# Scores and mixing products of a talking-heads attention as 64 by 64 pieces, with the keys in two halves

**Profile.** The page is one execution under the profiler, slowest core; times in us unless marked ns, Lnnn a source line. Parts: engine busy times, 40 slices in busy tenths (PEclk is TensorE's granted clock), DMA queues, the critical chain, the costliest instruction groups (busy, mean ns, idle before and its releaser), DMA issues. The chain is left out here.

```text
span 4688.7 us, 141401 instructions
## 1 busy us (share of the span) xinstructions
PE 4554.5 (97%) x58206; PEld 3744.1 (80%) x58206; DVE 2549.3 (54%) x7440; ACT 2183.1 (47%) x5035; POOL 1671.0 (36%) x2777
## 2 busy tenths in 40 slices
PE   6999998999889999999999999999999999999998
PEld 4666665776678888888888888888888888899998
DVE  5667886666555555455555555555555544442333
ACT  3443443555545554554455455445545544212443
POOL 1103335777633333333333333333333333001555
PEclk8999999999999999999999999999999999999999
DMA  4112110000000000000000000000000000232333
GB/s 109 23 30 48 38 31 7 1 2 1 1 14 2 13 13 2 20 13 13 3 13 13 2 13 13 7 8 13 13 2 13 13 3 17 74 90 66 65 65 56
DMA packets 122476, 110.77 MB, mean 24 GB/s; under 512 B 63975, under 2 KB 110396, under 8 KB 121844
## 3 DMA queue, kind: packets, MB, share of 16 engines
q1 hardware_dynamic: 94447, 66.34, 6.1%
q0 software_dynamic: 16768, 23.59, 2.9%
q10 hardware_dynamic: 10628, 11.80, 1.1%
HBM read 59.76 MB, written 41.48 MB: 22 GB/s over the span
## 5 line engine op out<-in xcount | busy, mean ns | idle before, releaser
L1937 POOL TENSOR_TENSOR th_qg<-th_qT,w_th_th 128x180 f32<-128x180 f32 x1760 | 846.3, 503 | 1617.1 <-PE PS L2231 1607.5
L2231 PE MATMUL PS<-th_kT,th_qg 64*125 64x274 f32 x10560 | 1420.5, 400 | 0.0
L2130 ACT ACTIVATE th_P<-PS 110x600 f32<-110x600 f32 x880 | 647.0, 735 | 1119.1 <-PE PS L2218 1119.1
L2048 DVE TENSOR_REDUCE th_nmx<-PS 125x1 f32<-125x548 f32 x880 | 641.0, 728 | 902.8 <-PE PS L2231 902.8
L2218 PEld LDWEIGHTS PS<-th_mixn,th_P 61*110 61x110 f32 x17600 | 985.8, 173 | 96.0 <-issue 20.2
L2231 PEld LDWEIGHTS PS<-th_kT,th_qg 64*125 64x125 f32 x10560 | 947.5, 184 | 136.9 <-issue 0.2
L2218 PE MATMUL PS<-th_mixn,th_P 61*110 61x60 f32 x17600 | 980.2, 254 | 3.5 <-ACT th_P L2130 1.8
L2140 ACT ACTIVATE th_P<-PS,th_nb 125x548 f32<-125x548 f32 x880 | 621.0, 706 | 106.9 <-DVE th_nb L2051 106.9
L1370 POOL TENSOR_SCALAR ga_P<-ga_P,ga_rw 110x110 f32<-110x110 f32 (+4 forms) x240 | 264.9, 1115 | 160.3 <-DVE ga_rw L1538 159.5
L2051 DVE TENSOR_SCALAR th_nb<-th_nmx,w_th_b 125x1 f32<-125x1 f32 x880 | 240.1, 273 | 32.2
L2256 PEld LDWEIGHTS PS<-th_P,th_v 110*32 110x32 f32 x11520 | 229.7, 110 | 28.6 <-issue 27.5
(11 more groups left out here) (364 smaller groups left out, 6407.3 us busy)
## 6 DMA issues: line engine op xcount, KB each, us to landing
pf_xT<-pf_spill SPq DMA_DIRECT2D x32, 412.5 KB, 5.4
ex_tokens<-th_xn SPq DMA_DIRECT2D x124, 82.5 KB
pf_spill<-pf_xT SPq DMA_DIRECT2D x16, 412.5 KB, 3.7
ex_turned<-th_rT SPq DMA_DIRECT2D x16, 412.5 KB, 3.1
ex_x<-ex_turned SPq DMA_DIRECT2D x32, 206.2 KB, 4.4
out_h<-X SPq DMA_DIRECT2D x16, 330.0 KB
ex_w<-in_L_ffn_W ACTq DMA_DIRECT2D x18, 288.0 KB
ex_w<-in_L_ffn_W ACTq DMA_DIRECT2D x8, 576.0 KB
```

The lines of the kernel that those rows point to most:

```text
L1937: ins = pool.tensor_tensor(qg[:, m % SB, :, 64 * s:64 * s + HQ].rearrange("p c (h n) -> p c h n", n=QH), qT[:, im % 2, :, at + s * QH:at + ...
L2048: dve.tensor_reduce(nmx[:, p:p + 1], PS[0:MR, bank:bank + 2, 0:HK], AX.XY, ALU.max, negate=True) \
L2130: act.activation(P2[:, :, :, at * QT:(at + 1) * QT].rearrange("p t h (s n) -> p s (t h) n", s=2), PS[0:R, MB:MB + 2, 0:VO].rearrange("p s ...
L2231: ins = pe.matmul(PS[0:MR, bank + a, 0:HK], qg[s, p, c, 0:MR], kT[s, im % 2, c, :], start=c == 0, stop=c == NC - 1)
```

**Starting point.**

| | before |
|---|---|
| median of the runs | 4690.89 us |
| profiled execution, span | 4688.7 us |
| TensorE products busy | 4554.5 us (97%) |
| TensorE weight loads busy | 3744.1 us (80%) |
| VectorE busy | 2549.3 us (54%) |
| ScalarE busy | 2183.1 us (47%) |
| GpSimd busy | 1671.0 us (36%) |
| score products, L2231, 10560 records | 1420.5 us, mean 400 ns |
| mixing products, L2218, 17600 records | 980.2 us, mean 254 ns |
| copy of the mixed tile, L2130, 880 | 647.0 us, mean 735 ns |
| exponential, L2140, 880, and its sum's reading | 706 ns and 202 ns |

**Computes.**

```python
q = split_heads(x @ wq.T + bq); k = split_heads(x @ wk.T + bk); v = split_heads(x @ wv.T + bv)
attn = einsum('bhnd,bhmd->bhnm', q, k) * scale
attn = einsum('gh,bhnm->bgnm', th1_w, attn) + th1_b
attn = softmax(attn, axis=-1)
attn = einsum('gh,bhnm->bgnm', th2_w, attn) + th2_b
out = einsum('bhnm,bhmd->bhnd', attn, v)
```

**Modification.** The keys' order in the mixed tile changes from five groups of 110 to two halves of 274, each in five groups of 55 (`KP`). The first half's keys stand on partitions 0 to 54, the second's on 64 to 118 (`PK` = 119). A mixing product of 110 keys becomes two of 55, one on each column half; a score product of 125 columns becomes two, of 64 and 61. `P` gets a second dimension for the halves, each with one column of padding. The weights of the values' product and the values themselves follow that order: the projection writes 64 rows to each column half, in twice as many products. The nine partitions in the gap, and the padding of `xT`, are set to zero once.

```diff
+HK = N // 2
+KP = NP // 2 // T
+PK = 64 + KP
+XW = NP + 8
...
-        v = sb("v", [R, 2, T, H, 32])
+        v = sb("v", [128, 2, T, H, 32])
...
-        P = sb("P", [MR, SB, NP])
-        P2 = sb("P2", [R, T, H, QL * QT])
+        P = sb("P", [MR, SB, 2, HK + 1])
+        P2 = sb("P2", [PK, T, H, QL * QT])
...
+                for q in (32, 96):
+                    dve.memset(PS[q:q + 32, MB:MB + 2, 0:VO], 0.0).then_inc(gapped, 1)
...
                         for t in range(4) if part == "V03" else (4,):
-                            to = PS[0:R, bank + t // 2 if t < 4 else bank + 1, t % 2 * D:(t % 2 + 1) * D]
+                            o, at = bank + t // 2 if t < 4 else bank + 1, t % 2 * D
                             for c in range(KC):
-                                ins = pe.matmul(to, xT[0:kin(c), c, t * R:(t + 1) * R], wv[0:kin(c), c, :],
-                                                start=c == 0, stop=c == KC - 1)
+                                for a in range(2):
+                                    n0 = a * HK + t * KP
+                                    ins = pe.matmul(PS[a * PC:(a + 1) * PC, o, at:at + D], xT[0:kin(c), c, n0:n0 + PC], wv[0:kin(c), c, :],
+                                                    start=c == 0, stop=c == KC - 1)
...
                         for t in range(T):
-                            for s in range(2):
-                                a = slice(64 * s, 64 * s + HQ + 1)
-                                ins = pe.matmul(PS[0:R, MB + s, t * HQ:(t + 1) * HQ], P[a, p, t * R:(t + 1) * R], mixn[a, p],
-                                                start=True, stop=True)
+                            for a in range(2):
+                                for s in range(2):
+                                    q = slice(64 * s, 64 * s + HQ + 1)
+                                    ins = pe.matmul(PS[64 * a:64 * a + KP, MB + s, t * HQ:(t + 1) * HQ], P[q, p, a, t * KP:(t + 1) * KP],
+                                                    mixn[q, p], start=True, stop=True)
...
                                 s = slice(a * PC, (a + 1) * PC)
-                                ins = pe.matmul(PS[0:MR, bank + a, 0:HK], qg[s, p, c, 0:MR], kT[s, im % 2, c, :],
-                                                start=c == 0, stop=c == NC - 1)
+                                for o, w in ((0, 64), (64, MR)):
+                                    ins = pe.matmul(PS[o:w, bank + a, 0:HK], qg[s, p, c, o:w], kT[s, im % 2, c, :],
+                                                    start=c == 0, stop=c == NC - 1)
...
-                                                    v[:, b % 2, t].rearrange("p h d -> p (h d)")[:, at:at + 32], P2[:, t, h, 0:nq],
+                                                    v[0:PK, b % 2, t].rearrange("p h d -> p (h d)")[:, at:at + 32], P2[:, t, h, 0:nq],
```

More of the change, by code:

```diff
@@ L1794, in talking_heads @@
     nc, X, PS, ident = k.nc, k.X, k.PS, k.ident
-    HALF, HK = NP // 2, N // 2
+    HALF = NP // 2
     NT = B * NTILE
@@ L1812, in talking_heads @@
         xn = sb("xn", [R, T, D])
-        xT = sb("xT", [C + 1, KC, NP])
+        xT = sb("xT", [C + 1, KC, XW])
         rT = sb("rT", [C + 1, KC, NP])
@@ L1828, in sem @@
             return nc.alloc_semaphore("th_" + name)
-        ready = sem("ready")
+        ready, gapped = sem("ready"), sem("gapped")
         var, powed, xn_in = sem("var"), sem("powed"), sem("xn_in")
@@ L1918, in _ @@
             def _(pool):
-                pool.memset(xT[C:C + 1], 1.0).then_inc(ready, 1)
+                pool.memset(xT[C:C + 1, :, 0:NP], 1.0).then_inc(ready, 1)
                 pool.wait_ge(ready, 1)
@@ L1923, in _ @@
                 pool.wait_ge(powed, 1)
-                for i, (a, x) in enumerate(((rT[C:C + 1], 1.0), (qg[:], 0.0), (P[:], 0.0), (v[:], 0.0))):
+                for i, (a, x) in enumerate(((rT[C:C + 1], 1.0), (qg[:], 0.0), (P[:], 0.0), (v[:], 0.0), (xT[:, :, NP:XW], 0.0))):
                     pool.memset(a, x).then_inc(ready, 1)
@@ L2103, in take @@
                             ins = act.activation(v[:, im % 2, 0:4, :, 0:HD].rearrange("p (a t) h d -> p a (t h) d", a=2),
-                                                 PS[0:R, bank:bank + 2, 0:2 * D].rearrange("p a (t d) -> p a t d", d=HD), ACT.Copy)
+                                                 PS[:, bank:bank + 2, 0:2 * D].rearrange("p a (t d) -> p a t d", d=HD), ACT.Copy)
                         else:
-                            ins = act.activation(v[:, im % 2, 4, :, 0:HD], PS[0:R, bank + 1, 0:D].rearrange("p (h d) -> p h d", d=HD),
+                            ins = act.activation(v[:, im % 2, 4, :, 0:HD], PS[:, bank + 1, 0:D].rearrange("p (h d) -> p h d", d=HD),
                                                  ACT.Copy)
@@ L2130, in _ @@
                         act.activation(P2[:, :, :, at * QT:(at + 1) * QT].rearrange("p t h (s n) -> p s (t h) n", s=2),
-                                       PS[0:R, MB:MB + 2, 0:VO].rearrange("p s (x n) -> p s x n", n=QH), ACT.Copy).then_inc(p2_in, 1)
+                                       PS[0:PK, MB:MB + 2, 0:VO].rearrange("p s (x n) -> p s x n", n=QH), ACT.Copy).then_inc(p2_in, 1)
                     ahead = [n + 3] if i in ENDS and n >= 0 else []
@@ L2139, in _ @@
                             act.wait_ge(mixed, m - SB + 1)
-                        act.activation(P[:, p, 0:N].rearrange("p (a n) -> p a n", a=2), PS[0:MR, bank:bank + 2, 0:HK], ACT.Exp,
+                        act.activation(P[:, p, :, 0:HK], PS[0:MR, bank:bank + 2, 0:HK], ACT.Exp,
                                        bias=nb[:, p:p + 1], accum_out=rs[:, p:p + 1]).then_inc(prob, 1)
@@ L2187, in product @@
                     elif part[0] == "V":
+                        if im == 0:
+                            pe.wait_ge(ready, 6)
                         for t in range(4) if part == "V03" else (4,):
-                            to = PS[0:R, bank + t // 2 if t < 4 else bank + 1, t % 2 * D:(t % 2 + 1) * D]
+                            o, at = bank + t // 2 if t < 4 else bank + 1, t % 2 * D
                             for c in range(KC):
-                                ins = pe.matmul(to, xT[0:kin(c), c, t * R:(t + 1) * R], wv[0:kin(c), c, :],
-                                                start=c == 0, stop=c == KC - 1)
+                                for a in range(2):
+                                    n0 = a * HK + t * KP
+                                    ins = pe.matmul(PS[a * PC:(a + 1) * PC, o, at:at + D], xT[0:kin(c), c, n0:n0 + PC], wv[0:kin(c), c, :],
+                                                    start=c == 0, stop=c == KC - 1)
                     else:
@@ L2200, in product, with stream @@
                     ins.then_inc(done[part[0]], 1)
-                def stream(count):
+                def stream(count, bank=MB):
                     for _ in range(count):
-                        pe.matmul(PS[:, MB, 0:2 * D], ident[0:C, :], wk[0:C].rearrange("p c n -> p (c n)"), start=True, stop=True)
+                        pe.matmul(PS[:, bank, 0:2 * D], ident[0:C, :], wk[0:C].rearrange("p c n -> p (c n)"), start=True, stop=True)
                 TAIL = {"Y03": 4, "Ra": 7, "La": 1}
-                stream(5)
+                stream(5, 2 * SB - 1)
                 pe.wait_ge(ready, 1)
@@ L2214, in _ @@
                             pe.wait_ge(p2_in, n)
+                        else:
+                            pe.wait_ge(gapped, 2)
                         for t in range(T):
-                            for s in range(2):
-                                a = slice(64 * s, 64 * s + HQ + 1)
-                                ins = pe.matmul(PS[0:R, MB + s, t * HQ:(t + 1) * HQ], P[a, p, t * R:(t + 1) * R], mixn[a, p],
-                                                start=True, stop=True)
+                            for a in range(2):
[3 more added lines that the diff above has]
+                                                    mixn[q, p], start=True, stop=True)
                         ins.then_inc(mixed, 1)
```

**Predicted.** TensorE was taken to bound the talking-heads stage, with 1.44 us of scores and 0.93 us of mixing a tile. Mixing at 0.68 us saves 0.25 us over 880 tiles, 220 us, giving 4470 us, range 4350 to 4630.

**Effect.** The kernel now needs 5.6% less time.

The changed kernel takes 4430.77 us (median of four runs, 4421.55 to 4434.59) against 4690.98 us before: a ratio of 0.9444, 95% interval 0.9431 to 0.9458. The profiled execution has a span of 4427.1 us. The time forecast was 4470 us, in a range of 4350 to 4630.

The account below looks back on a forecast made before the run.

Parts of the forecast that it names:

- The shorter load: Mixing products: half the load, 55 columns fewer, takes 43 ns off 93, giving 50 up to about 65 ns a pair.
- The mixing product: Mixing in the talking-heads stage, 40 pairs on four pieces: 0.68 us a tile from 0.93, 220 us less over 880 tiles.
- Scores unchanged: Score products still stream 274 columns six times on each piece, so they stay at 1.44 us a tile.
- Splitting the scores as a step without effect: Score products, also cut to 64 by 64 pieces, were kept at 1.44 us a tile, with no change counted.
- The way to slower: Two pieces on one row half do not overlap: scores double by 1.44 us a tile, 5960 us; slower had chance 0.13.
- The rest: Values, their reordered weights and two clears move by a few us; the mixed tile's copy stays under the scores.

**Why the prediction was right.**

The changed kernel took 4430.77 us where 4470 was forecast, in a range of 4350 to 4630, and faster by over 0.2% had a chance of 0.80. The main cause is the one that was named: in the mixing product the columns loaded as weights, not those streamed, set the time, and 64 by 64 pieces halve the load while four of them work side by side: mixing fell from 0.924 to 0.527 us a tile. Two terms of the sum, though, were mis-sized in opposite directions, and that it came within 40 us is in part luck.

- **The shorter load: right.** A pair of load and product on its piece was forecast at 50 to 65 ns in place of 93. It is 0.527 us / 10 = 52.7 ns. With the kernel before loading 66 columns of 110, the other 44 left out (and so fewer rows written) and all else equal, mixing fell from 0.924 to 0.594 us a tile and the kernel took 4410.99 us: 0.75 ns for each column not loaded, where 0.78 was read from the trace. The Trainium skill, "TensorE: Matmul & The Clock Gate", section "LDWEIGHTS (loading the stationary operand)", gives a load's time in ns as its columns divided by 1.2; by it an estimate is 92 ns for 110 columns, 55 for 66 and 46 for 55. The pairs measured here, 92.4, 59.4 and 52.7 ns, agree for 110 columns and are longer than that for the short loads.
- **The mixing product: mis-sized.** It was put at 0.68 us, above the pairs' own 0.50 to 0.65, because no issue quicker than 21 ns a pair, that of the values' products, had been seen. That 21 ns was the values' streaming shared by four pieces, not a limit of issue: the changed kernel does 40 mixing pairs in 0.527 us, 13 ns a pair, and with half of the pairs left out a steady tile stayed at 1.92 us. So mixing gained 0.40 us a tile, not 0.25. One reading beside it was off too: the values' pairs, 85 ns for 90 columns and 97 for 100, give 0.94 to 0.97 ns a column streamed, or 1.2 by their difference; the lower bound had been put at 0.85.
- **Scores unchanged: nearly.** They were kept at 1.44 us, as their streams stay 274 columns long. They went from 1.445 to 1.394 us, another 45 us over 880 tiles that the sum did not have.
- **The supply of instructions: missing from the sum.** By the steady tile the gain is (2.368 - 1.920) x 880 = 394 us; 260 were measured. A tile has about 130 TensorE instructions in place of 66, and 256 of them, one block of 16 KB, are used up in 3.8 us. TensorE stops for up to 1.3 us at block borders: all 136 gaps of over 0.3 us within products, from 1400 to 3600 us, lie at the same place of a block and end 1.2 to 1.6 us after a block has landed. With half of the mixing pairs left out, about 90 instructions a tile, two such gaps are left, and the kernel took 4301.92 us, 129 us less, although a tile without a stop is no shorter. The Trainium skill, "Runtime: NRT & Kernel Launch", section "Instruction fetch mechanics", says that instructions come in blocks of 16 KiB, 256 each, and that crossing a border is mostly hidden. The trace agrees on the block, 513 packets of 16 KB for 131424 instructions, and differs on the cost here, 99 us in 2200.
- **Splitting the scores as a step without effect: wrong.** The sum gave the split of the scores no price and no gain. It gains little itself but it must come along. With mixing alone in 64 by 64 pieces the kernel took 4579.16 us, and with scores alone 4905.76 us, slower than before. Where successive products differ in their pieces' shape, both borders of a tile together cost 0.29 us in the first run and 0.34 us in the second, some 257 and 295 us over 880 tiles. The Trainium skill, "TensorEngine Tiling (Array Packing)", section "Key Properties", says that a change of tiling mode drains the engine; the cost at each border, 0.14 to 0.18 us, is in keeping with that, though no trace shows the drain itself.
- **The way to slower: did not happen.** Had two pieces on one row half not overlapped, scores would have doubled by 1.44 us; they got 0.05 us shorter.
- **The rest: right.** The values' products, put at a change of a few us, stayed as they were (206.4 us against 203.7), and the mixed tile's copy stayed hidden: TensorE waited for it twice, 0.9 and 0.8 us.

So an estimate of the gain without stops, from the run with half of the mixing pairs left out, is 389 us (4691 to 4302), 170 more than forecast, and 129 of it went back to the supply of instructions.

**What to carry to other kernels.**

Where a product streams fewer columns than it loads, as the 60 against 110 here, try a shorter load; but give the products that alternate with it pieces of the same shape: with mixing alone cut, the borders took back 257 of the 349 us that its shorter products gain (0.397 us by 880). Count instructions as well: cutting products into pieces doubled them here, from 66 to 130 a tile, and when 256 are used up faster than a block arrives, stops appear in the middle of products, as idle time for which the profile names no wait. Before concluding that a busy engine has nothing left, compare its quickest tiles with the mean: here 1.92 against 2.06 us.

**What the runs showed of the hardware that was not expected.**

A change of pieces' shape between two successive products, 64 by 128 to 64 by 64 or back, cost 0.14 to 0.18 us. TensorE took 40 pairs of load and product in 0.527 us, 13 ns a pair, on four pieces. Its instructions arrive in 16 KB for 256, and each stop ended 1.2 to 1.6 us after such a block had landed. At 3.8 us a block, as steady tiles of the changed kernel want it, it stopped at 136 of 513 borders by over 0.3 us within mixing or scores; at 5.1 to 5.5 us a block in three other runs, at hardly any. Why some runs of such tiles pass without a stop (fetches 3.7 us apart from 2434 to 2442 us) and others do not is left open.
